# Writing out the loop over the layers on every engine: 104 slots per stack in straight code, waits on constants

## The diff under test

All 104 slots of each stack are written out on each engine; `it` is now always `None`, so that all waits compare with constants. What the code had read off `it` (the first and last slots with more waits, the weights of the next layer) is read off the slot number instead: the loop's 80 slots keep the waits that they had.

```diff
         def all_slots(engine, slot, s):
-            for c in range(AHEAD):
-                slot(c, None, s)
-            with engine.Fori(0, DEPTH - 1) as it:
-                for c in range(AHEAD, AHEAD + TPL):
-                    slot(c, it, s)
-            for c in range(AHEAD + TILES - TPL, LAST):
+            for c in range(LAST):
                 slot(c, None, s)
...
-                if it is None:
+                if not AHEAD <= c < AHEAD + TILES - TPL:
                     return
-                nxt = bass.ds(it + 1, 1)
-                if c == AHEAD:
-                    sp.wait_ge(s_w1, by_layer(1, s * DEPTH, it, 1))
-                    sp.wait_ge(s_prb, by_layer(1, s * DEPTH, it, 1))
+                l = (c - AHEAD) // TPL + 1
+                nxt = slice(l, l + 1)
+                if c % TPL == AHEAD:
+                    sp.wait_ge(s_w1, by_layer(1, s * DEPTH + l - 1, it, 1))
+                    sp.wait_ge(s_prb, by_layer(1, s * DEPTH + l - 1, it, 1))
                     up_weights(nxt)
...
-                edge = it is None
+                edge = c < AHEAD or c >= AHEAD + TILES - TPL
```

## What the kernel has to compute

```python
def ffn_stack(x, ...):                       # x: (1, 2048, 128) float32, DEPTH = 6 layers
    for i in range(6):
        x = attn_layer(shift_tokens(x), Wqkv[i], q_scale[i], k_scale[i], Wo[i]) + x   # 16 heads, window 32, rotary
        x = ffn_layer(shift_tokens(x), ln_g[i], ln_b[i], W1[i], b1[i], W2[i], b2[i]) + x   # LayerNorm, GELU gate
    return x
x = x + 0.5 * ffn_stack(layernorm(x), ...)   # stack 0
x = x + retention(layernorm(x), ...)         # 8 heads, a scan over the tokens
x = x + 0.5 * ffn_stack(layernorm(x), ...)   # stack 1, the same weights
```

## The kernel as it stood

| what | value |
|---|---|
| time, median of 3 runs | 3785.5 us (3777.61 to 3786.74) |
| the profiled execution | 3795.51 us, its span 3793.7 us, mean granted TensorE clock 0.952 |
| TensorE matmul busy | 3497.9 us, 92% of the span |
| TensorE weight load busy | 1888.3 us, 50% |
| VectorE, ScalarE, GpSimd busy | 2843.3, 2380.7, 2295.1 us |
| chain of waits that ended last, by engine | PE 81%, issue 10%, DVE 3%, ACT 3% |
| queues of kind "instruction" | 7.05 MB (q8) and 1.67 MB (q14), for 129,350 instructions |
| granted clock from 557 to 575 us, and from 355 to 400 us | 0.81, and 1.00 |

### Its profile

One profiled execution on the slowest core, in us unless ns is written; L12 is line 12 of the kernel. 1 busy time (PEld: TensorE's weight loads), 2 busy tenths in 40 slices (PEclk: granted clock), 3 DMA queues, 4 the chain that ended last, 5 costly groups with the idle time before them and its releaser, 6 DMA issues.

```text
span 3793.7 us, 129350 instructions
## 1 busy us (share of the span) xinstructions
PE 3497.9 (92%) x51660; PEld 1888.3 (50%) x51660; DVE 2843.3 (75%) x6058; ACT 2380.7 (63%) x4153; POOL 2295.1 (60%) x2171
## 2 busy tenths in 40 slices
PE   3799999999999999999676899999999999999997
PEld 2355555545545545555343455555545545545553
DVE  1788878878878878886324888878878878878884
ACT  1567766766756766766202567667667666766674
POOL 0677667657667667664001767666767666766761
PEclk6899999999999999999766999999999999999998
DMA  5000000000000000000100000000001001001000
GB/s 182 10 14 22 22 15 23 20 15 23 20 15 23 20 16 23 21 11 19 35 0 2 12 13 23 22 15 23 22 14 34 12 14 34 12 15 33 13 5 12
DMA packets 50170, 83.76 MB, mean 22 GB/s; under 512 B 7168, under 2 KB 37120, under 8 KB 47232
## 3 DMA queue, kind: packets, MB, share of 16 engines
q1 hardware_dynamic: 49536, 75.05, 6.3%
HBM read 67.69 MB, written 7.34 MB: 20 GB/s over the span
## 4 chain that ended last, share of the span: by engine, by line
PE 81%; issue 10%; DVE 3%; ACT 3%; POOL 1%; DMA 1%; SPq 0%; DVEq 0%; ACTq 0%; POOLq 0%
PE VS L869 18%; PE QA L809 17%; PE TB L828 10%; PE TB L893 7%; PE VS L916 7%; PE TB L852 6%; PE FB L942 3%; PE FB L943 3%; PE FB L951 3%; PE VS L907 2%; ACT KT L448 2%; PE TB L836 1%; PE FB L927 1%; PE FB L932 1%; DMA KT<-in_w_out 1%
## 5 line engine op out<-in xcount | busy, mean ns | idle before, releaser
L330 POOL TENSOR_TENSOR QN<-T 128x512 f32<-128x512 f32 x768 | 979.2, 1275 | 668.0 <-DVE T L595 668.0
L337 POOL TENSOR_TENSOR QN<-QN,RR 128x512 f32<-128x512 f32 x768 | 800.7, 1043 | 316.0 <-DVE RR L616 316.0
L809 PE MATMUL QA<-WQ,Y 128*128 128x512 f32 x1536 | 807.8, 624 | 67.9 <-DVE T L595 25.0
L869 PE MATMUL VS<-MW,Y 128*32 128x512 f32 x6144 | 738.7, 598 | 3.5 <-DVE Z L668 3.5
L434 ACT ACTIVATE SQ<-QA 128x512 f32<-128x512 f32 x768 | 458.7, 597 | 291.4 <-PE QA L809 256.1
L595 DVE TENSOR_TENSOR T<-QA,TAB 128x256 f32<-128x256 f32 x1536 | 571.7, 413 | 4.6 <-issue 4.6
L590 DVE TENSOR_TENSOR T<-QA,TAB 128x512 f32<-128x512 f32 x768 | 523.1, 681 | 47.7 <-issue 20.9
L454 ACT ACTIVATE V<-VS 128x512 f32<-128x512 f32 x768 | 461.2, 600 | 90.9 <-PE VS L869 90.3
L622 DVE TENSOR_TENSOR Y<-TB,Y 64x128 f32<-64x128 f32 x384 | 110.9, 289 | 521.0 <-PE TB L836 518.3
L603 DVE TENSOR_REDUCE SSQ<-SQ 128x8 f32<-128x512 f32 x768 | 487.3, 676 | 0.0
L893 PEld LDWEIGHTS TB<-CST,QN 128*128 128x128 f32 x3072 | 363.1, 142 | 223.1 <-issue 186.4
(11 more groups left out here) (154 smaller groups left out, 4307.2 us busy)
## 6 DMA issues: line engine op xcount, KB each, us to landing
TAB<-in_tables SPq DMA_DIRECT2D x192, 128.0 KB, 2.1
WQ<-in_w_qk SPq DMA_DIRECT2D x48, 256.0 KB, 3.3
MW<-m_dram SPq DMA_DIRECT2D x12, 1024.0 KB, 5.5
m_dram<-QN SPq DMA_DIRECT2D x6, 1024.0 KB, 4.9
W1R<-in_w SPq DMA_DIRECT2D x12, 341.0 KB, 3.4
KT<-in_w_vt SPq DMA_DIRECT2D x6, 512.0 KB, 5.8
KT<-in_w_out SPq DMA_DIRECT2D x6, 512.0 KB, 6.6
W<-in_w SPq DMA_DIRECT2D x12, 192.0 KB, 2.4
```

What stands on the lines that cost most here:

```text
L330: po.tensor_tensor(QN[:, n % 2, k, :], T1[:, k, :], T2[:, k, :], ALU.add).then_inc(s_add, 1)
L337: po.tensor_tensor(heads(QN[:, m % 2, k, :]), heads(QN[:, m % 2, k, :]), RR[:, m % 2, 8 * k:8 * k + 8].unsqueeze(2).to_broadcast([P, 8, DH ...
L809: mm(QA[:, k % 2, :], Y[:, j * P:(j + 1) * P], WQ[:, k, :], start=True, stop=True).then_inc(s_qk, 1)
L869: last = mm(VS[32 * q:32 * q + 32, w % 2, :], Y[:, a:a + WIN], MW[:, q, :], start=True, stop=True, tile_position=(0, 32 * q), skip_group_c ...
```

## Timing with the edit

Change in run time: -1.2%.

| | before | after |
|---|---|---|
| median time | 3784.68 us (3777.61 to 3786.74, 4 runs) | 3739.72 us (3732.28 to 3743.83, 4 runs) |
| ratio | | 0.9882, 95% interval 0.986 to 0.9904 |
| profiled execution, its span | 3795.51 us, 3793.7 us | 3736.32 us, 3734.5 us |
| TensorE matmul busy | 3497.9 us, 92% | 3459.0 us, 93% |
| instructions | 129,350 | 123,226 |

The change saves 45.0 us, 1.2%. The forecast was 3720 us, with a range of 3700 to 3745 us: the measured time lies in the range, and the saving was put 20 us too high. The two profiled executions lie 59 us apart. Some 10 us of that lies between the stacks, in code that the change does not touch: from the last score matmul of stack 0 to the first QK projection of stack 1 it took 285.8 us in the profiled execution of before (which lies 10.8 us above its median) and 275.9 us in that of after.

What follows compares the result with a forecast made beforehand. The prediction took TensorE to bound the kernel in the stacks. Removing eight jumps back was to save 4 x 10.16 + 4 x 5.98 = 64.6 us, giving 3785.5 - 65 = 3720 us, in a range from 3700 to 3745 us.

Steps and rivals of the forecast that it cites:

- That the jumps are the cost, and on TensorE's path: At the eight jumps back of the stacks' loops, every engine halts with no work saved up, so all the cost delays TensorE.
- The size of a jump: At the end of loop passes: 10.16 us per jump in stack 0, 5.98 us in stack 1, 64.6 us over eight.
- a little more: Around the jumps, the clock, granted at 0.81 there, may give some further saving; no size was given.
- Nothing for the register waits: In the looped slots, dropping the register arithmetic behind waits saves nothing, as slots with constants do not run closer.
- New code costs nothing: In the written-out slots, fetching adds no halts, as the loop seems to fetch each pass anew already; counted as nothing.
- The rival that the prediction named: In the 160 looped slots, fetching written-out code halts TensorE 3.88 us in every four: 155 us, about 3876 us; slower 0.05.

## Afterwards

### Why the prediction was nearly right, and where its sum missed

**The main cause.** The kernel is faster because TensorE and VectorE no longer stand still behind a jump at the end of a loop pass. There were four such jumps in each of the two stacks, and a pass had 16 slots, steps of the software pipeline. The four slots around each jump became 73.6 us shorter in all, 5.9 us of it by a table load of ScalarE that moved ahead of a wait. About 24 us of it was given back in the other slots. There straight code put the edges of TensorE's instruction blocks (256 instructions, one transfer) late in the runs of quick score matmuls (128 small matmuls and their weight loads per slot), and TensorE ran out of instructions: in these slots the stops grew from 5.4 to 30.4 us, and in the whole kernel to 26 stops, 34.7 us. What is left, 49.6 us by the two traces, was 45.0 us in the medians (3784.68 to 3739.72 us). With the edges moved away from those runs, the time fell by a further 22.6 us, to 3717.13 us.

That the time lay in the forecast range of 3700 to 3745 us is in part luck: two terms were off in opposite directions, the jumps by 9 us too little and the new code by 24 us that were counted as nothing.

**That the jumps are the cost, and on TensorE's path: right.** With the loop on VectorE alone the kernel took 3761.76 us, on TensorE alone 3749.53 us, on ScalarE and GpSimd 3755.63 us, against 3739.72 us with none. In the slots around the jumps these three cost 21.8, 42.8 and 12.0 us. Their sum, 76.6 us, is close to the 73.6 us of the loop on all engines together. So the price is that of several engines standing one behind the other, not that of the slowest jump: TensorE stood for 3.78 us, and VectorE, which reaches its own jump only after TensorE's first work of the next slot, for 2.47 and 1.00 us more.

The Trainium skill says in "Runtime: NRT & Kernel Launch", section "Instruction fetch mechanics", that a taken branch to code outside the fetched pages makes the engine wait for a transfer. The trace agrees: TensorE stood for 3.78 us from 553.16 us on, with a transfer of its instructions begun at 553.61 us, and VectorE for 2.47 us from 561.71 us on, with one begun at 562.22 us.

**The size of a jump: somewhat too small.** The prediction took 10.16 us for a jump in stack 0 and 5.98 us in stack 1, from one jump each, 64.6 us in all. The two were the cheapest of their stacks: between the same two matmuls the kernel before takes some 42 to 43.4 us at the four jumps of stack 0 and some 38 to 40 us at those of stack 1. By the four slots around each, a jump cost 6.7 to 11.9 us, 73.6 us together, or 67.7 us without ScalarE's table load. The jumps differ with TensorE's clock. Windows of the kernel before around four of them, two in each stack (the granted clock is the third number from the end):

```profile
546.00:577.00 31.00, 24.17 (x328) 12.72 (x330) 19.56 (x41) 12.20 (x24) 16.16 (x16) 0.89 0.07 19
830.00:861.00 31.00, 23.49 (x380) 12.62 (x381) 18.13 (x38) 10.92 (x22) 15.02 (x15) 0.83 0.08 19
2515.00:2543.00 28.00, 22.85 (x409) 12.60 (x408) 18.17 (x38) 11.46 (x23) 15.21 (x15) 0.94 0.08 22
2792.00:2823.00 31.00, 25.59 (x471) 14.26 (x473) 22.10 (x46) 13.87 (x28) 18.25 (x17) 1.00 0.09 25
```

The jumps in them cost 10.1, 11.9, 7.4 and 6.7 us: the lower the clock, the dearer. The other four, at 0.83, 0.83, 0.94 and 0.88, cost 11.9, 10.1, 7.5 and 8.0 us, so the clock is not all of it. The clock fell from 2.4 to 1.2 GHz for some us after TensorE had stood still at a jump: after the stop of 3.88 us in the first window it was 0.50 from 558 to 560 us, and the 64 attention matmuls there took 3.37 us, against 1.89 us a slot later. Where it did not fall, the jump cost 6.7 us. The prediction named the clock, at 0.81 around a jump, but gave it no term beyond "a little more", although its own 10.16 us already held part of it. After the change the granted clock is 1.00 in every window between 350 and 1700 us and between 2100 and 3600 us.

**Nothing for the register waits: near nothing in sum, but not in its parts.** The prediction counted nothing for waits whose value is worked out from a register, since slots with constants do not run closer. Two effects hide behind that, and nearly cancel. On TensorE the slots became longer with constants: away from the jumps, two in every four by 0.07 to 0.08 us (medians 16.40 to 16.47 us and 18.98 to 19.05 us), which comes to about 6 us over the 160 slots that had been in the loop (40 x 0.15). With TensorE alone in the loop they go back to 16.40 and 18.98 us, so it is TensorE's own instructions that differ. On ScalarE the register cost time: once per pass it held the load of the GELU's table (1.28 us) behind a wait of 1.45 us for TensorE. With constants, the traces show, the load runs ahead of that wait, and the fifteenth slot of each pass became 0.5 to 0.8 us shorter, 7.5 us over ten passes.

**New code costs nothing: this step failed.** The prediction read straight code off a stretch of 31.81 us without a stop, and held it unlikely that fetching would halt TensorE, since the loop too fetches each pass anew. That premise was right, the conclusion wrong. In a loop every pass begins at the same instruction, so that the block edges fall at the same places in each pass (36 transfers in every pass behind a jump back), and here at harmless ones: the kernel before had 4 stops in its score matmuls, three of them in straight code and one, of 0.32 us, in a loop pass. Written out, a slot of those that had been in the loop has 533 to 573 instructions on TensorE, not a multiple of 256, so the edges wander through the slots, and 26 of 192 runs of scores were hit. The same 31.81 us stretch, with the same code, took 35.32 us after the change, with stops of 1.49 and 1.56 us. The rival that the prediction named, a halt of 3.88 us in every fourth slot for 155 us, had the right mechanism, but 155 us where the stops came to 34.7 us.

That the edges are the cause is shown by moving them. With 278 small matmuls added so that no edge fell into the last quarter of such a run, the stops were gone, 26 to none. The time stayed at 3739.7 us where these matmuls all went to one place of the array, at 55 ns an instruction, and fell to 3717.13 us where they went to four places in turn, and 20 instructions took 0.46 us.

The same section of the Trainium skill says that instructions come in blocks of 16 KiB, 256 of them, and that crossing an edge is "mostly hidden". The trace agrees with the first: 411 transfers of 16 KB, and stops 256 instructions or multiples of it apart. For the second the measurement decides: 26 of the 411 blocks stopped a run of scores here, for up to 2.0 us each.

**What stays open.** A late edge was needed for a stop, but not enough: 47 runs had one in their last quarter, and 26 stopped. Each of these went on 2.3 to 2.7 us after its transfer had begun, while in the 21 others the last transfer had begun at least 3.9 us ahead; what makes TensorE ask for a block at the time it does was not tried. Nor was it tried what makes two in four of TensorE's slots 0.07 us longer with constants, or a run that changes ScalarE's one wait alone.

### What to carry to other kernels

Price a loop's jump by comparing the same slots with and without it, at several jumps and with the clock of each, and add the engines that reach their jumps one behind the other. Before taking straight code to be free, look for runs of some 200 instructions that TensorE goes through in less time than passes from the start of a block's transfer until it goes on (here 1.4 us against 2.3 us): there it matters where the block edges fall, and a loop fixes that place while straight code lets it wander. A few cheap instructions ahead of slow work can move an edge, if their own price is measured first. And where a loop works out a wait's value from a register, look at what stands behind it that could have run ahead, such as the load of a table.

### What the runs showed of the hardware that was not expected

- All 26 stops in runs of 128 score matmuls and their weight loads (1.41 us without a stop) came where a block of 256 instructions ended in the run's last quarter, and lasted 0.6 to 2.0 us. Another 21 runs with such an edge did not stop.
- Small matmuls (64x32 weights, 64 columns) follow each other every 11 ns when they go in turn to eight places of the array, and every 55 ns when all go to one; over four places, 20 instructions took 0.46 us.
- ScalarE loaded the table of its GELU (1.28 us) before the GELU's input was there when the waits had constants, and only behind a wait of 1.45 us for that input when the value of a second wait came from a register.
